# Weight splitting of the second to sixth weight set moved from GpSimd to ScalarE and VectorE

### What is the reference?

```python
x = rotate(x, cond, P, W, b)                       # x + ((x U) R - x U) U^T, R = expm(skew(cond))
for l in range(3):
    m = silu(cond) @ W_ada + b_ada                 # six vectors of 288 per batch
    q, k, v = split(modulate(ln(x), m[0], m[1]) @ W_qkv + b_qkv)       # 16 heads of 18
    x = x + m[2] * (softmax(q @ k.T / sqrt(18)) @ v @ W_proj + b_proj)
    h = modulate(ln(x), m[3], m[4])
    if l < 2:
        x = x + m[5] * (gelu(h @ W1 + b1) @ W2 + b2)                   # 288 -> 1152 -> 288
    else:
        x = x + m[5] * sum(gate[e] * (gelu(h @ W1[e] + b1[e]) @ W2[e] + b2[e]) for e in range(4))
```

### Which lines change?

GpSimd keeps the split of set 0 only. Sets 1, 3, 5 (MLP) are split in turns 0 to 5 of the attention before them: ScalarE rounds piece b at the start of the second half of turn b, VectorE subtracts it at the start of the second half of turn b + 1. Sets 2 and 4 (attention) are split at m = 3 of passes 1, 2, 3 of the MLP before them. The queue of SyncE issues the attention's gates and two of the MLP's gates between the loads. TensorE waits for the count of VectorE's pieces instead of GpSimd's sets.

```diff
+ATTENTION_AT = 3
...
-        by_pool = sets_before[FIRST_PAIR_SET]
+        by_pool = sets_before[1]
...
+            def attention_gate(l, b):
+                t = b + l * B
+                sp.wait_ge(s["t_xd"], t * LT + 1)
+                sp.dma_start(gate_a[:], mods_d[l, b, 2 * C:3 * C].partition_broadcast(P)).then_inc(s["l_gate"], 16)
...
                 for k in range(KM):
                     stage_free(i + k)
                     load(i + k, stage[(i + k) % 2][:], w1[k * P:(k + 1) * P, :])
+                if gates:
+                    for b in range(KM):
+                        attention_gate(l, b)
                 stage_free(i + KM)
                 tail_rows(i + KM, w1[KM * P:C, :], b1, F)
                 for j, (f0, f1) in enumerate(W2_PIECES):
+                    if gates:
+                        attention_gate(l, KM + j)
...
         def pass_piece(n, m):
 
+            if n < FIRST[2]:
+                l, c = PASSES[n][0], PASSES[n][2]
+                return (2 * l + 2, c - 1) if c and m == ATTENTION_AT else None
...
-            pool.wait_ge(s["e_mod"], 4 * LAYERS)
-            pool.wait_ge(s["l_aup"], 16 * (D - 1))
-            split_mlp(1, 0)
-            for l in range(1, LAYERS):
-                pool.wait_ge(s["t_v"], l * B * LT)
-                split_attention(l)
-                pool.wait_ge(s["m_f2"], l * CHUNKS * CT)
-                split_mlp(2 * l + 1, 0)
...
+                def rounded_weights(w, j):
+
+                    piece = sets_before[w] + j
+                    act.wait_ge(s[f"l_stage{piece % 2}"], staged_count(piece))
+                    for x, hi, _, _, _ in piece_views(w, j):
+                        last = act.activation(hi, x, ACT.Copy)
+                    last.then_inc(s["v_hi"], 1)
...
                     more, inside = b + 1 < B, b >= 0
+                    if 0 <= b < MLP_PIECES:
+                        if b == 0:
+                            act.wait_ge(s["e_mod"], 4 * LAYERS)
+                            act.wait_ge(s["m_f2"], FIRST[l] * CT)
+                        rounded_weights(2 * l + 1, b)
...
+                def rest_of_weights(w, j):
+
+                    dve.wait_ge(s["v_hi"], split_count(w, j))
+                    for _, _, x, hi, low in piece_views(w, j):
+                        last = V.tensor_tensor(low, x, hi, ALU.subtract)
+                    last.then_inc(s["v_done"], 1)
...
                     more, norm = b + 1 < B, b + 3 < B + CB
+                    if 0 < b <= MLP_PIECES:
+                        rest_of_weights(2 * l + 1, b - 1)
```

More of the change, by code:

```diff
@@ L323, in tail_rows, with mlp_gates @@
                     load(i, stage[i % 2][TROWS + r:TROWS + r + 1, 0:n], bias.rearrange("(o n) -> o n", o=1))
+            def mlp_gates(l, c):
+                if l or c >= 2:
+                    sp.wait_ge(s["m_x"], (l * CHUNKS + c - 1) * CT)
+                for i in range(CB):
+                    sp.dma_start(gate[:, c % 2, i, :], mods_d[l, c * CB + i, 5 * C:6 * C].partition_broadcast(P)
+                                 ).then_inc(s[f"l_gate{c % 2}"], 16)
             def attention_weights(l):
@@ L330, in attention_weights @@
                     load(i + k, stage[(i + k) % 2][:, 0:3 * C], qkv[k * P:(k + 1) * P, :])
+                if l:
+                    for c in range(2):
+                        mlp_gates(l - 1, c)
                 stage_free(i + KM)
@@ L337, in attention_weights, with mlp_weights @@
                              ).then_inc(s["l_wp"], 16)
-            def mlp_weights(w, l, e, slot):
+            def attention_gate(l, b):
+                t = b + l * B
+                sp.wait_ge(s["t_xd"], t * LT + 1)
+                sp.dma_start(gate_a[:], mods_d[l, b, 2 * C:3 * C].partition_broadcast(P)).then_inc(s["l_gate"], 16)
+            def mlp_weights(w, l, e, slot, gates=False):
                 w1, w2, b1, b2 = (a[L[l][n]] for n in ("w1", "w2", "b1", "b2"))
@@ L354, in mlp_weights @@
                          w2[f0 * P:f1 * P, :].rearrange("(f p) c -> p f c", p=P))
+                if gates:
+                    for b in range(KM + len(W2_PIECES), B):
+                        attention_gate(l, b)
                 if (l, e) != (0, 0) and w != 6:
@@ L382, in _ @@
             sp.wait_ge(s["l_mods"], 16 * LAYERS)
[L384 to L396, removed]
             def store(c):
@@ L403, in _ @@
             for l in range(2):
-                mlp_weights(2 * l + 1, l, 0, 0)
-                attention_gates(l)
+                mlp_weights(2 * l + 1, l, 0, 0, gates=True)
                 attention_weights(l + 1)
-                for c in range(CHUNKS):
+                for c in range(2, CHUNKS):
                     mlp_gates(l, c)
-            mlp_weights(5, 2, 0, 0)
-            attention_gates(2)
+            mlp_weights(5, 2, 0, 0, gates=True)
             mlp_weights(6, 2, 1, 1)
@@ L428, in pass_piece, with split_count @@
         def pass_piece(n, m):
+            if n < FIRST[2]:
+                l, c = PASSES[n][0], PASSES[n][2]
+                return (2 * l + 2, c - 1) if c and m == ATTENTION_AT else None
             pair, second = divmod(n - FIRST[2], 2)
             w = FIRST_PAIR_SET + pair
-            if n < FIRST[2] or w > FIRST_PAIR_SET + 2 * E - 2 or m not in SPLIT_AT[second]:
+            if w > FIRST_PAIR_SET + 2 * E - 2 or m not in SPLIT_AT[second]:
                 return None
             return w, sum(len(x) for x in SPLIT_AT[:second]) + SPLIT_AT[second].index(m)
+        def split_count(w, j):
+            return sets_before[w] + j + 1 - by_pool
         def piece_views(w, j):
-            i, slot = sets_before[w] + j, (w + 1) % 2
-            x = stage[i % 2]
+            x, r = stage[(sets_before[w] + j) % 2], slice(2 * TAIL, TK - 1)
+            if w in (2, 4):
+                qk, v = x[:, 0:2 * C].rearrange("p (h d) -> p h d", d=HD), x[:, 2 * C:3 * C]
+                if j < KM:
+                    return [(qk, wqk_h[:, j, :, 0:HD], qk, wqk_h[:, j, :, 0:HD], wqk_l[:, j, :, 0:HD]),
+                            (v, wv_h[:, j, :], v, wv_h[:, j, :], wv_l[:, j, :])]
+                return [(qk[0:TK], wqk_t[:, :, 0:HD], qk[r], wqk_t[r, :, 0:HD], wqk_t[r, :, 0:HD]),
+                        (v[0:TK], wv_t[:], v[r], wv_t[r, :], wv_t[r, :])]
+            slot = (w + 1) % 2 if w >= FIRST_PAIR_SET else 0
             if j < KM:
-                return x[:], w1_h[slot][:, j, :], x[:], w1_h[slot][:, j, :], w1_l[slot][:, j, :]
+                return [(x[:], w1_h[slot][:, j, :], x[:], w1_h[slot][:, j, :], w1_l[slot][:, j, :])]
             if j == KM:
-                r = slice(2 * TAIL, TK - 1)
-                return x[0:TK, :], w1_t[slot][:], x[r, :], w1_t[slot][r, :], w1_t[slot][r, :]
+                return [(x[0:TK, :], w1_t[slot][:], x[r, :], w1_t[slot][r, :], w1_t[slot][r, :])]
             f0, f1 = W2_PIECES[j - KM - 1]
             x = x[:, 0:(f1 - f0) * C].rearrange("p (f c) -> p f c", c=C)
-            return x, w2_h[slot][:, f0:f1, :], x, w2_h[slot][:, f0:f1, :], w2_l[slot][:, f0:f1, :]
+            return [(x, w2_h[slot][:, f0:f1, :], x, w2_h[slot][:, f0:f1, :], w2_l[slot][:, f0:f1, :])]
         @block.gpsimd
@@ L500, in split_attention @@
                 pool.sem_inc(s["w_set"], 1)
[L502 to L522, removed]
             pool.wait_ge(s["e_v"], 4)
@@ L706, in _ @@
                             w, j = pass_piece(n, m)
-                            if j == 0:
+                            if j == 0 and l == 2:
                                 act.wait_ge(s["m_f2"], n * CT)
[L709 to L712, removed]
+                            elif j == 0:
+                                act.wait_ge(s["t_v"], (l + 1) * B * LT)
+                            rounded_weights(w, j)
                     if l == 2 and e == 0:
@@ L1207, in _ @@
                             w, j = pass_piece(n, m)
-                            dve.wait_ge(s["v_hi"], (w - FIRST_PAIR_SET) * MLP_PIECES + j + 1)
-                            x, hi, low = piece_views(w, j)[2:]
-                            V.tensor_tensor(low, x, hi, ALU.subtract).then_inc(s["v_done"], 1)
+                            rest_of_weights(w, j)
                         if m == 5 and l == 2 and e:
@@ L1418, in _ @@
                 pe.wait_ge(s["l_wp"], 32 * (l + 1))
-                pe.wait_ge(s["w_set"], 2 * l + 1)
+                if l:
+                    pe.wait_ge(s["v_done"], split_count(2 * l, ATTN_PIECES - 1))
+                else:
+                    pe.wait_ge(s["w_set"], 1)
                 def output(t, lt, bank=MISC):
@@ L1618, in fc1 @@
                         pe.wait_ge(s["n_h"], units_m[l] + c * CB + CB)
[L1619 to L1623, removed]
+                        pe.wait_ge(s["v_done"], split_count(weight_set(l, e, c) - 1, MLP_PIECES - 1))
                     if n > FIRST[l] or m >= 2:
```

### Where does the old version spend its time?

One profiled execution on the slowest core, in us unless ns is written; L12 is line 12 of the kernel. 1 busy time (PEld: TensorE's weight loads), 2 busy tenths in 40 slices (PEclk: granted clock), 3 DMA queues, 4 the chain that ended last, 5 costly groups with the idle time before them and its releaser, 6 DMA issues. The chain is left out here.

```text
span 2038.6 us, 32967 instructions
## 1 busy us (share of the span) xinstructions
PE 1833.8 (90%) x13281; PEld 1480.5 (73%) x13281; DVE 1212.1 (59%) x3424; ACT 774.5 (38%) x1347; POOL 101.5 (5%) x98
## 2 busy tenths in 40 slices
PE   7788996779999799699998996899988999999998
PEld 4355873467777598567776886677767999999997
DVE  5675655447677465667765666567755454564434
ACT  2000000235545354254554442454544344553432
POOL 0300001200000100400001004000000000000000
PEclk9999999969999799799997997799998999999999
DMA  5110101100000000100001011000001112221100
GB/s 136 32 42 1 42 1 34 31 1 5 7 4 7 28 25 30 41 3 5 7 4 31 25 30 41 1 7 5 7 4 59 51 53 62 62 85 45 50 18 24
DMA packets 36119, 58.45 MB, mean 29 GB/s; under 512 B 4517, under 2 KB 30448, under 8 KB 35970
## 3 DMA queue, kind: packets, MB, share of 16 engines
q1 hardware_dynamic: 35970, 56.38, 9.9%
HBM read 53.78 MB, written 2.53 MB: 28 GB/s over the span
## 5 line engine op out<-in xcount | busy, mean ns | idle before, releaser
L1094 DVE TENSOR_TENSOR mid_l<-mid,mid_h 128x512 fp32r<-128x512 f32 x216 | 148.7, 692 | 274.1 <-ACT mid L697 273.3
L1031 DVE TENSOR_REDUCE nmax<-ps 128x4 f32<-128x1024 f32 x192 | 235.0, 1224 | 101.7 <-PE ps L1491 100.9
L696 ACT ACTIVATE mid_h<-ps 128x512 fp32r<-128x512 f32 x216 | 129.6, 600 | 393.4 <-PE ps L1396 393.4
L1644 PE MATMUL ps<-w_h,mid_h 128*128 128x288 f32 x864 | 258.4, 299 | 12.3 <-DVE mid_l L1094 9.8
L628 ACT ACTIVATE p_t<-ps 128x1024 f32<-128x1024 f32 x192 | 196.9, 1026 | 171.3 <-PE ps L1517 171.1
L1644 PE MATMUL ps<-w_h,mid_l 128*128 128x288 f32 x864 | 257.9, 299 | 0.0
L1644 PE MATMUL ps<-w_l,mid_h 128*128 128x288 f32 x864 | 257.6, 298 | 0.0
L1644 PEld LDWEIGHTS ps<-w_h,mid_h 128*128 128x128 f32 x864 | 165.2, 191 | 23.6 <-DVE mid_l L1094 14.5
L1644 PEld LDWEIGHTS ps<-w_l,mid_h 128*128 128x128 f32 x864 | 165.2, 191 | 8.8
L1644 PEld LDWEIGHTS ps<-w_h,mid_l 128*128 128x128 f32 x864 | 164.8, 191 | 0.0
L1517 PE MATMUL ps<-q_r,k_r 32*128 32x256 f32 x768 | 131.8, 339 | 24.9 <-ACT p_t L628 22.6
(11 more groups left out here) (285 smaller groups left out, 3666.8 us busy)
## 6 DMA issues: line engine op xcount, KB each, us to landing
stage<-in_L_cond_w_dram SPq DMA_DIRECT2D x36, 576.0 KB
stage<-in_L_cond_w_dram SPq DMA_DIRECT2D x36, 144.0 KB
gate_a<-mods_scratch SPq DMA_DIRECT2D x24, 144.0 KB, 3.1
gate<-mods_scratch SPq DMA_DIRECT2D x24, 144.0 KB, 3.6
x_sb<-in_x_dram SPq DMA_DIRECT2D x1, 2304.0 KB, 24.2
stage<-in_L_cond_W_fc_dram SPq DMA_DIRECT2D x4, 576.0 KB
out_dram<-x_sb SPq DMA_DIRECT2D x4, 576.0 KB, 4.2
w_nat<-in_L_cond_W_dram SPq DMA_DIRECT2D x4, 567.0 KB
```

What stands on the lines that cost most here:

```text
L696: act.activation(mid_h[:, m % RING, :], ps[:, 2 + m % 2, :], ACT.Gelu_apprx_tanh)
L1031: V.tensor_reduce(nmax[:, :, 2 * p:2 * p + 2, ONE].rearrange("p l i -> p i l"), ps[:, MAXIMA:MAXIMA + 2, :].rearrange("p i (l t) -> p i l ...
L1094: V.tensor_tensor(mid_l[:, m % RING, :], mid32[:, m % RING, :], mid_h[:, m % RING, :], ALU.subtract).then_inc(s["m_lo"], 1)
L1644: last = pe.matmul(ps[:, 4 + i, 0:C], x[:, m % RING, cols], y[slot][:, m, :], start=(m == 0 and j == 0), stop=(m == FT - 1 and j == 2))
```

### What were the times without the change?

| what | measured |
|---|---|
| time, median of 3 runs | 2042.95 us (2040.91 to 2044.17) |
| the profiled execution, its span | 2040.32 us, 2038.6 us |
| TensorE, VectorE, ScalarE, GpSimd busy | 90%, 59%, 38%, 101.5 us |
| GpSimd's splits: first attention; then MLP and attention sets in turn | 80.7 to 90.4; 347.8 to 368.8, 690.4 to 700.4, 825.1 to 846.8, 1110.8 to 1120.8, 1245.4 to 1266.9 us |
| TensorE waits for `k_lo` of VectorE, line 1410 | 29.1 us in 24 waits, the longest 13.3 us |
| granted clock from 836 to 848, 854 to 860, 860 to 872 us | 0.50, 1.00, 0.50 to 0.55 |
| the same from 406 to 418 us, at the start of the first attention, without GpSimd | 0.50 |
| VectorE, 128x288 added in SBUF during an attention (line 1017) | 0.459 us each |
| VectorE, during the first GpSimd block: line 910, two of line 920, one of line 923 | 1.30, 3.41, 2.60 us |
| the same two of line 920 and one of line 923, a round later | 0.83, 0.18 us |

### Faster or slower?

Run time went down by 1.7%.

The kernel after took 2006.18 us (median of 4 runs, 2003.70 to 2013.82), the kernel before 2041.93 us (4 runs, 2038.48 to 2044.17): a ratio of 0.9833 with a 95% interval of 0.9802 to 0.9864. The profiled execution took 2003.70 us, its span is 2002.0 us, 36.6 us less than before; it is the fastest of its four runs.

The account below looks back on a forecast made before the run. VectorE, slowed by GpSimd's weight splitting, was taken to bound the second and third attention's start. Gains 10.2 + 12.6 + 3 + 4 + 2 + 5, less 2, gave about 35 us: 2008 us, range 1996 to 2022 us.

Parts of the forecast that it names:

- the MLP's starts: Where GpSimd had split the attention's weights, at the MLP's start: an estimated gain of 2 us.
- The two waits: TensorE's waits for k_lo at the start of the second and third attention: 10.2 and about 12.6 us should go.
- Statistics and clock: Tiny statistics operations behind the eight 128x288 ones: 3 us gained; low granted clock after idle time, two places: 5 us.
- The rotation stage: An operation (line 920) there took 3.41 us beside GpSimd, 0.83 us a round later: an estimated gain of 4 us.
- What the pieces cost: Split pieces added to ScalarE and VectorE in six turns of each attention, mostly in idle time: 2 us charged.
- the slower side at 2049 us: Pieces in the three attentions don't fit the idle time, costing 41 us against the 35 us gain; chance of slower 0.03.

### Why was the prediction right?

**The main cause.** The kernel became 35.8 us faster (2041.93 to 2006.18 us) mainly because GpSimd no longer runs beside VectorE while VectorE alone holds up TensorE. The decisive run gave GpSimd its old operations back, on columns that nobody uses, at the start of the second and third attention: the changed kernel then took 2035.26 us, 29.1 us more, while no load was moved back, with VectorE's eight operations of 128x288 at 16.5 us instead of 3.1 and TensorE waiting 13.44 us for `k_lo`. In the traces, 27.9 of the 30.8 us that the change gave at these two starts are lost again. The remaining 6.7 us of the times are explained in part only: 2.3 us lie at the MLP's starts, and the rest is not shown to come from GpSimd.

**How the two engines meet.** In that run a VectorE operation with two inputs in SBUF lasted until a GpSimd operation was over: 2.91 us beside a subtraction of 2.75 us, 1.39 us beside a cast of 1.37 us, where four undisturbed ones take 1.55 us. When GpSimd's operations were cut in two, with the same columns in all, the wait for `k_lo` halved from 13.44 to 6.68 us. The Trainium skill, on the page SBUF — State Buffer, section Who interferes with whom, says it in this way: "A DVE instruction with two SBUF inputs contends with a GpSimd instruction that reads SBUF". The trace agrees, with 2.91 us for one against 1.55 us for four. The same section of the Trainium skill says that the access is held for the whole instruction and not shared, and names a reduction and operations with one SBUF input outside the two-port modes as free of it; by that the halved wait is as it should be, and so is what the run showed that only delayed GpSimd's old block until the eight operations were done: beside that block, maxima taken from PSUM (1.23 us) and subtractions from PSUM (0.69 us) kept their times.

**The two waits (forecast 10.2 and 12.6 us).** They gave 10.8 and 13.2 us, read from the same operation's start in the two traces. The reckoning took 0.459 us for one operation, the time of the same shape elsewhere, and was a little too careful: undisturbed, four of them take 1.55 us, 0.39 us each.

**Statistics and clock (forecast 3 and 5 us).** Together 6.8 us in the traces, but only a part is shown to come from the change. At the second attention 2.4 us came back, and there three of the tiny statistics operations had taken 1.54, 0.33 and 0.65 us beside GpSimd's block and take 0.15 or 0.16 us undisturbed. At the third attention they had taken 0.15 to 0.17 us already before, so this term had ground at one place only. The 4.4 us gained there came nearly all after GpSimd's block had ended, in a stretch where the granted clock had been 0.50 to 0.54 from 1280 to 1298 us, at or near its lower level of 1.2 GHz. As forecast, part of the low clock stayed: after the change it is 0.50 to 0.53 from 1250 to 1262 us. But with GpSimd's work given back, and a wait of 13.29 us as long as before, the clock was low (0.50) for 12 us too, from 1284 to 1296 us, and this part of the attention took only 0.6 us more than after the change. So the 4.4 us are not shown to be the change's, and that they come near the 5 forecast for the clock is luck as far as the runs show.

**The rotation stage (forecast 4 us).** Its first round ended 4.4 us earlier, and 2.6 us were left at the first attention. That GpSimd's leaving gave this is not shown: the first `k_lo` of the first attention came at 418.71, 420.38 and 424.69 us in the three kernels with GpSimd idle in the rotation stage (one execution each), and at 421.27 and 422.62 us in the two with its block there.

**The MLP's starts (forecast 2 us).** 1.2 and 1.1 us where GpSimd had split the attention's weights. This is the change's: from the last `k_lo` to the end of the MLP's first pass it is 78.0 us in the two kernels with that split on GpSimd and 76.8 or 76.9 us in the three without. Another 1.2 us were gained in the third layer (the gain in the traces grows from 35.4 to 36.6 us), where it had split nothing: a lower clock there before, 0.72 against 1.00 in the matching 6 us. That last gain is not the change's doing in any way that the runs show: the kernel in which GpSimd kept all its work, with only its block delayed, is as fast there as the changed one.

**What the pieces cost (forecast 2 us).** About 0.3 us in all: 0.15, 0.01 and 0.11 us over the turns of the three attentions, nothing over the passes. ScalarE and VectorE each had idle time ahead of a value for which TensorE waits anyway, and no piece came late from the loads, so the slower side at 2049 us had no ground. The sum came out at 36.6 us in the traces against 35. The two waits, which carry it, were right by their mechanism; with the statistics at the second attention and the MLP's starts, and less the pieces, about 28 us are shown to be the change's. The other 8 us (rotation 2.6, the third attention's clock 4.4, the third layer 1.2) are differences between single executions, so that the sum met the time as closely as it did is partly luck.

### What carries over to other kernels?

A busy share says nothing of what an engine costs others: GpSimd was busy 101.5 of 2038.6 us, and 43 us of such work, given back to it for nothing, cost 29 us. Where GpSimd reads SBUF, look at the durations of VectorE's SBUF operations beside it, not only at their waits; a 0.16 us operation at 2.48 us is such a hold, and its price goes by GpSimd's operation, not its own. Small pieces of elementwise work can go to the busier engines for almost nothing (0.3 us here) if they stand just ahead of a wait of theirs that is longer than the piece.

### What did the runs show of the hardware that was not expected?

The rotation loop kept no steady time: in the trace after, with the first round 4.4 us earlier, each later round took about 1.0 us longer than before. The transposes at the start of the second round, in TensorE's timeline before and after:

```profile
374.38 1.52 PE L1371 MATMUL ps<-ident,xn 128*96 128x128 f32 x12 [1.11 <-DVE xn L920]
```

```profile
369.97 2.79 PE L1383 MATMUL ps<-ident,xn 128*96 128x128 f32 x12 [1.11 <-DVE xn L925]
```

The granted clock there, in a table by stretches (us, busy us of PE, PEld, DVE, ACT, POOL, clock, DMA share, GB/s), before and after:

```profile
375.00:384.00 9.00, 7.54 (x38) 4.75 (x36) 2.88 (x11) 3.25 (x10) 0.00 (x0) 1.00 0.00 0
```

```profile
375.00:384.00 9.00, 7.89 (x33) 5.19 (x32) 2.96 (x10) 2.98 (x9) 0.00 (x0) 0.81 0.00 0
```

The clock is 1.00 before (2.4 GHz) and 0.81 after, that is partly at 1.2 GHz, in a loop whose instructions are the same. It doesn't come from the change alone: in the kernel before with only GpSimd's later blocks delayed, whose rotation stage is that of the kernel before, two of the later rounds are as slow, here the third:

```profile
383.88 2.79 PE L1371 MATMUL ps<-ident,xn 128*96 128x128 f32 x12 [1.11 <-DVE xn L920]
```

So the rounds differ between executions, and a few us in this stage, the forecast's 4 us among them, can't be read from one trace each. The granted clock doesn't account for all of it: with GpSimd's work given back, the twelve products `l_x` by `u_nat` of the first round took 5.38 us against 2.89 us after the change, though the clock of that stretch reads 1.00 and 0.99. Why a round takes the slower time is open; no run here was made for it.

A second thing: when GpSimd's block was moved behind the eight operations, a TENSOR_SCALAR of two columns, with one tensor input, took 2.47 us where it takes 0.17 us undisturbed; it ended 0.02 us after a GpSimd subtraction of 2.61 us. The section Who interferes with whom of the Trainium skill's page SBUF — State Buffer counts `tensor_scalar` among the operations that can take both ports; the trace agrees, down to two columns.
